# Two attention layers of a four-stage kernel: work moved from VectorE to GpSimd and ScalarE, and a new order of the steps

## The edit

The sine products of turns 0 and 1 go to GpSimd as a step "sin". The square for the variance goes to ScalarE as a step "sq", and the copy of the values as a step "v" there. The first half of the split goes to GpSimd for turns 1, 2 and 3; turn 0's stays on VectorE. AT is new for all steps. In it the split's first half and the whole preparation of turn 1 stand before the last maxima of turn 0, turn 3's split no longer stands in front of the last two maxima of turn 2, and turn 1's "result" and "x" stand before turn 0's splita.

```diff
-        "result": ((440.797,), (480.55,)),
+        "result": ((451.183,), (476.9,)),
-        "x": ((442.223,), (481.01,), (527.88,), (558.87,)),
+        "x": ((453.067,), (477.36,), (529.15,), (551.09,)),
-        "qkvk": ((454.95, 463.065), (492.62, 497.16), (533.26, 535.11), (563.73, 565.53)),
+        "qkvk": ((463.065, 465.282), (491.07, 492.79), (534.01, 535.19), (555.95, 557.75)),
-        "last": ((473.917,), (506.65,)),
+        "last": ((475.35,), (500.07,)),
-        "splita": ((475.35,), (508.29,), (537.11,), (566.76,)),
+        "splita": ((479.16,), (501,), (535.71,), (558.27,)),
-        "splitb": ((474.46,), (507.81,), (538.2,), (566.28,)),
+        "splitb": ((479.29,), (510.82,), (542.31,), (568.44,)),
+        "sin": ((464.29, 465.66), (491, 492.72)),
+        "sq": ((470.49,), (496.78,)),
-        "v": ((472.983,), (513.49,), (535.55,), (589.99,)),
+        "v": ((488.67,), (503.35,), (541.14,), (573.22,)),
         "top", first and last of each turn:
-            482.81 .. 505.75,  515.63 .. 536.4,   545.31 .. 573.24,  574.96 .. 593.32
+            486.17 .. 509.25,  510.87 .. 532.42,  545.21 .. 566.87,  568.5 .. 587.45
-        "yk": ((523.55,), (554.51,), (595.1,), (608.63,)),
+        "yk": ((525.34,), (546.73,), (590.25,), (603.35,)),
...
     def pool_step(pool, i, step, n):
...
+        elif step == "sin":
+            pool.wait_ge(*qkv_kept(i, n + 1))
+            pool.wait_ge(*split_made_a(i - 1, 0))
+            if i == 1 and n == 0:
+                pool.wait_ge(*done.V0)
+            r2, qk = products[i % 2][1][:, n], qkv[:, n, 0:QK[False] * D]
+            for z in range(2):
+                v = lambda ap: ap.rearrange("p (h d z) -> p h d z", h=QK[False], z=2)
+                s = table[False]["sin"][:, n].rearrange("p (d z) -> p d z", z=2)[:, :, z]
+                last = pool.tensor_tensor(v(r2)[:, :, :, z], v(qk)[:, :, :, 1 - z], bc(s, 1, QK[False]), ALU.mult)
+            last.then_inc(sin_made.sem, 1)
+        elif step == "splita" and i > 0:
+            pool.wait_ge(*prep_step[causal](i % B, PREP_STEPS[causal]))
+            pool.wait_ge(*qk_made(i - 1, PAIRS // 2))
+            pool_splits_a[i].eng = pool
+            split_parts(nc.gpsimd, pool_splits_a[i], i, 0).then_inc(split_made_a.sem, 1)
...
     def act_step(act, i, step, n):
...
+        elif step == "sq":
+            act.wait_ge(*rot_prep(i, PREP_STEPS[False] - 4))
+            nc.scalar.activation(products[i % 2][1], products[i % 2][0], ACT.Square).then_inc(sq_made.sem, 1)
+        elif step == "v":
+            act.wait_ge(*qkv_kept(i, 2))
+            act.wait_ge(*o_made(i - 1, 0))
+            if i == 0:
+                act.wait_ge(values_cleared, 3)
+            copy(V_pad[:, i % 2, :, 0:KV[causal], 0:D], heads(qkv[:, :, QK[causal] * D:QKV[causal]], KV[causal])).then_inc(v_padded.sem, 1)
...
     def dve_step(dve, i, step, n):
...
         elif step == "rope" and n == 2:
+            dve.wait_ge(*sin_made(i, 2))
             prep(tt(t1, t1, t2, ALU.add))
...
         elif step == "rope":
-            prep(tt(t2, t1, t1, ALU.mult))
+            dve.wait_ge(*sq_made(i, 1))
             prep(red(hvar[:], heads(t2, qk_n), op=ALU.add, axis=X_AXIS))
...
-        elif step == "splita":
+        elif step == "splita" and i == 0:
```

More of the change, by code:

```diff
@@ L1034, in head_attention @@
     values_cleared, rows_made = m.sem("values_cleared"), m.sem("rows_made")
-    PREP_STEPS, TAIL_STEPS, SPLIT_STEPS, TOP_STEPS = {False: 33, True: 8}, {False: 8, True: 3}, {False: 9, True: 11}, 4
+    PREP_STEPS, TAIL_STEPS, SPLIT_STEPS, TOP_STEPS = {False: 28, True: 8}, {False: 8, True: 3}, {False: 9, True: 11}, 4
     (out_ready, out_made, out_read, var0_made, var_made, var2_made, rstd0_made, rstd_made, rstd2_made, xh_made, xT_made, xT_kept, qkv_made,
-     qkv_kept, hvar_made, hstd_made, rot_prep, cau_prep, split_made_a, split_made_b, v_padded, qk_made, qk_kept, s_made, top_made,
+     qkv_kept, hvar_made, hstd_made, rot_prep, cau_prep, sin_made, sq_made, split_made_a, split_made_b, v_padded, qk_made, qk_kept, s_made, top_made,
      top_part, top_split, topT_made, topT_kept, sT_made, p_made, o_made, o_kept, ot_made, att_made, attf_made, attT_kept, y_made, y_read,
@@ L1040, in head_attention @@
         out_ready=1, out_made=1, out_read=1, var0_made=1, var_made=1, var2_made=1, rstd0_made=1, rstd_made=1, rstd2_made=1, xh_made=1,
-        xT_made=1, xT_kept=1, qkv_made=2, qkv_kept=2, hvar_made=1, hstd_made=1, rot_prep=PREP_STEPS[False], cau_prep=PREP_STEPS[True],
+        xT_made=1, xT_kept=1, qkv_made=2, qkv_kept=2, hvar_made=1, hstd_made=1, rot_prep=PREP_STEPS[False], cau_prep=PREP_STEPS[True], sin_made=2, sq_made=1,
         split_made_a=1, split_made_b=1, v_padded=1, qk_made=PAIRS, qk_kept=PAIRS, s_made=PAIRS, top_made=H,
@@ L1051, in head_attention @@
     AT = {
-        "whole": ((440.045,), (475.29,)),
-        "wflip": ((441.57,), (476.61,)),
-        "result": ((440.797,), (480.55,)),
-        "x": ((442.223,), (481.01,), (527.88,), (558.87,)),
[L1056 to L1060, removed]
@@ L1061, in head_attention @@
-        "qkvk": ((454.95, 463.065), (492.62, 497.16), (533.26, 535.11), (563.73, 565.53)),
[L1062 to L1065, removed]
-        "v": ((472.983,), (513.49,), (535.55,), (589.99,)),
-        "last": ((473.917,), (506.65,)),
+        "whole": ((443.715,), (474.4,)),
@@ new lines, in head_attention @@
+        "wflip": ((448.255,), (476.01,)),
+        "result": ((451.183,), (476.9,)),
+        "x": ((453.067,), (477.36,), (529.15,), (551.09,)),
+        "x1": ((454.95,), (484.36,)),
+        "xh": ((456.833,), (487.66,), (531.17,), (553.11,)),
+        "rad": ((458.717,), (488.08,)),
+        "xT": ((458.99,), (487.89,), (531.37,), (553.31,)),
+        "r0": ((444.99,), (478.54,)),
+        "r1": ((454.3,), (485.89,), (529.58,), (551.52,)),
+        "qkvk": ((463.065, 465.282), (491.07, 492.79), (534.01, 535.19), (555.95, 557.75)),
@@ L1068, in head_attention @@
+        "qkv": ((462.5, 463.87), (489.53, 491.45), (533.01, 534.19), (554.95, 556.64)),
+        "xTkeep": ((460.83,), (487.67,), (531.15,), (553.09,)),
+        "rope": ((466.103, 466.925, 467.747, 468.568, 471.23), (492.34, 493.43, 494.59, 496.08, 498.41), (534.45, 535.63), (557.05, 558.19)),
[1 row of a table added]
         "qk": (
[4 rows of a table removed]
[4 rows of a table added]
         ),
         "s": (
[4 rows of a table removed]
[4 rows of a table added]
         ),
         "topT": (
-            (490.37, 494.64, 500.48, 508.48),
-            (521.42, 525.26, 533.36, 539.13),
-            (551.22, 557.66, 564.69, 576.29),
@@ L1084, in head_attention @@
-            (580.95, 585.67, 591.76, 596.05),
+            (495.78, 501.49, 509.66, 512.01),
+            (520.64, 523.71, 527.34, 534.69),
+            (552.53, 558.44, 566.93, 569),
+            (577.17, 582.32, 584.88, 589.78),
         ),
         "sT": (
[4 rows of a table removed]
-        ),
[L1092 to L1096, removed]
-        ),
-        "o": ((518.19, 520.23), (550.29, 551.8), (586.67, 589.09), (604.69, 606.02)),
@@ L1099, in head_attention @@
-        "att": ((522.15,), (553.17,), (591.51,), (607.35,)),
-        "y": ((523.23,), (554.13,), (594.78,), (608.31,)),
-        "splita": ((475.35,), (508.29,), (537.11,), (566.76,)),
-        "top": (
[4 rows of a table removed]
-        ),
-        "ok": ((519.16, 521.2), (550.85, 552.18), (587.05, 589.47), (605.07, 606.4)),
-        "yk": ((523.55,), (554.51,), (595.1,), (608.63,)),
-        "xdone": ((527.34,), (558.33,)),
-        "root": ((471.61,), (504.96,)),
-        "keep": (
[4 rows of a table removed]
-        ),
[4 rows of a table added]
+        ),
+        "pv": ((504.67, 510.99, 515.21, 519.1), (528.67, 534.83, 536.56, 540.31), (566, 571.34, 577.99, 580.66), (587.36, 591.55, 593.77, 597.35)),
@@ new lines, in head_attention @@
+        "o": ((520.78, 522.13), (541.99, 543.32), (583.47, 585.02), (598.81, 600.14)),
+        "att": ((523.46,), (544.79,), (587.11,), (601.47,)),
+        "y": ((524.42,), (545.75,), (589.33,), (602.43,)),
+        "last": ((475.35,), (500.07,)),
+        "splita": ((479.16,), (501,), (535.71,), (558.27,)),
+        "top": (
[4 rows of a table added]
+        ),
+        "ok": ((521.76, 523.11), (542.97, 544.3), (584.45, 586), (599.79, 601.12)),
+        "yk": ((525.34,), (546.73,), (590.25,), (603.35,)),
+        "xdone": ((528.61,), (550.55,)),
@@ L1118, in head_attention @@
+        "root": ((471.61,), (498.46,)),
+        "keep": (
[4 rows of a table added]
+        ),
+        "v": ((488.67,), (503.35,), (541.14,), (573.22,)),
         "topkeep": (
[L1119 to L1122, removed]
+            (495.41, 501.24, 509.29, 511.78),
+            (520.27, 523.58, 527.35, 534.86),
+            (554.09, 558.07, 566.56, 570.42),
+            (577.35, 582.26, 585.39, 590.22),
@@ L1123, in head_attention @@
         ),
         "exp": (
[4 rows of a table removed]
[4 rows of a table added]
         ),
```

(41 more changed lines are left out.)

## The computation

```
# third stage: q, k, v of 16 heads; after the turn, q and k are normalized per head
q, k, v = heads(ln(x) @ q_w + q_b), heads(ln(x) @ kv_w + kv_b)
out_r = xr * fr - xi * fi            # xr, xi: even and odd features
out_i = xr * fi + xi * fr
q, k  = layer_norm(turned q, k over the 8 features of a head) * ln_w + ln_b
x     = layer_norm(x + softmax(q @ k.T / sqrt(8)) @ v @ out_w + out_b)
# fourth stage, its attention: 16 heads for q, 4 for k and v
h = rmsnorm(x);  q, k = rope(h @ Wq), rope(h @ Wk);  v = h @ Wv
h = clip(x + softmax(causal(q @ k.T / sqrt(8))) @ v @ Wo)
```

## The kernel as it stood

| | |
|---|---|
| measured, median of 3 | 750.81 us |
| the profiled execution: its own time; span of its slowest core | 747.61 us; 745.7 us |
| mean granted TensorE clock, that core | 0.916 |
| VectorE's first copy of turn 0's q, k, v; its last operation of turn 3 | starts 537.4 us; starts 683.19 us |
| VectorE busy in 545-565, 565-585, 585-605 us | 18.37, 16.71, 16.44 us |
| TensorE busy in the same stretches; granted clock | 9.70, 14.49, 14.43 us; 0.68, 0.67, 0.79 |
| VectorE busy in 605-625, 625-645, 645-665 us | 14.65, 15.85, 11.98 us |
| GpSimd busy in 545-565, 565-585, 585-605 us | 6.79, 4.62, 10.45 us |
| GpSimd busy in 605-625, 625-645, 645-665 us | 9.76, 7.80, 7.01 us |
| sine products of the rotary turns on VectorE (L1488) | 8 of 0.286 us |
| square of the turned q and k on VectorE (L1499) | 0.680 and 0.691 us |
| copy of the values on VectorE (L1513) | 2 of 0.278 us, 2 of 0.190 us |

### One profiled run, no edit

The page is one execution under the profiler, slowest core; times in us unless marked ns, Lnnn a source line. Parts: engine busy times, 40 slices in busy tenths (PEclk is TensorE's granted clock), DMA queues, the critical chain, the costliest instruction groups (busy, mean ns, idle before and its releaser), DMA issues. The chain is left out here.

```text
span 745.7 us, 16770 instructions; the slowest of 8 cores (741.3 to 745.7 us)
## 1 busy us (share of the span) xinstructions
PE 612.4 (82%) x6021; PEld 387.9 (52%) x6056; DVE 595.3 (80%) x1222; ACT 471.3 (63%) x981; POOL 437.4 (59%) x509
## 2 busy tenths in 40 slices
PE   9206569999999999999999999998747688694994
PEld 6206236665666565656565656565524244352563
DVE  3998589898989899989998999888688886752545
ACT  2020469797979797978888888987534665462220
POOL 4000798978887888888888879797122525420000
PEclk9757799999999999999999999999985799996898
DMA  6600101010601061107010601000510000000000
GB/s 157 198 0 0 43 20 51 1 51 1 185 15 52 1 169 29 51 1 196 6 48 14 185 22 32 25 26 2 169 53 1 2 1 2 2 2 0 1 1 15
DMA packets 34388, 34.10 MB, mean 46 GB/s; under 512 B 6529, under 2 KB 26754, under 8 KB 34306
## 3 DMA queue, kind: packets, MB, share of 16 engines
q1 hardware_dynamic: 33584, 32.69, 15.6%
q10 hardware_dynamic: 722, 0.35, 0.3%
HBM read 21.75 MB, written 0.26 MB: 30 GB/s over the span
## 5 line engine op out<-in xcount | busy, mean ns | idle before, releaser
L672 POOL TENSOR_TENSOR stack_t<-stack_qc,stack_sinq 128x256 f32<-128x256 f32 x192 | 145.9, 781 | 49.5 <-ACT stack_qc L701 49.5
L666 POOL TENSOR_TENSOR stack_rn<-stack_ss,all_neg_half 128x8 f32<-128x8 f32 x96 | 162.6, 1694 | 12.9 <-DVE stack_ss L875 12.9
L764 PE MATMUL stack_q_ps<-early_wqk,stack_XT 128*128 128x512 f32 x192 | 106.5, 641 | 1.8 <-DVE stack_qk L894 1.8
L716 ACT COPY early_QT<-stack_tr_ps 64x256 f32<-64x256 f32 x192 | 70.6, 368 | 45.0 <-PE stack_tr_ps L776 39.7
L875 DVE TENSOR_REDUCE stack_ss<-stack_sq 128x8 f32<-128x512 f32 x96 | 65.0, 678 | 9.8 <-ACT stack_sq L697 9.8
L697 ACT ACTIVATE stack_sq<-stack_q_ps 128x512 f32<-128x512 f32 x96 | 58.3, 607 | 21.4 <-PE stack_q_ps L764 21.3
L776 PEld LDWEIGHTS stack_tr_ps<-all_first_ident,stack_qk 128*128 128x128 f32 x384 | 45.2, 143 | 48.4 <-DVE stack_qk L894 28.9
L776 PE MATMUL stack_tr_ps<-all_first_ident,stack_qk 128*128 128x128 f32 x384 | 61.2, 283 | 9.1 <-DVE stack_qk L894 8.7
L789 PE MATMUL stack_s_ps<-early_KT,early_QT 128*64 128x64 f32 x1536 | 55.6, 226 | 10.8 <-ACT early_KT L718 6.9
L677 POOL TENSOR_TENSOR stack_t<-stack_t 128x512 f32<-128x512 f32 x48 | 61.1, 1273 | 3.6 <-DVE stack_t L883 1.8
L701 ACT COPY stack_qc<-stack_q_ps 128x512 f32<-128x512 f32 x96 | 57.1, 595 | 3.0 <-PE stack_q_ps L764 1.4
(11 more groups left out here) (308 smaller groups left out, 1423.5 us busy)
## 6 DMA issues: line engine op xcount, KB each, us to landing
stack_V<-stack_V SPq DMA_DIRECT2D x24, 384.0 KB, 3.4
early_wqk<-in_wqkv SPq DMA_DIRECT2D x12, 512.0 KB, 6.4
early_wv<-in_wqkv SPq DMA_DIRECT2D x6, 512.0 KB, 8.2
early_wo<-in_wo SPq DMA_DIRECT2D x6, 512.0 KB, 10.3
early_w<-in_w SPq DMA_DIRECT2D x6, 341.0 KB, 8.8
stack_V<-stack_V SPq DMA_DIRECT2D x24, 64.0 KB, 3.1
early_w<-in_w SPq DMA_DIRECT2D x6, 192.0 KB, 6.7
early_wqk<-in_moe_w_g SPq DMA_DIRECT2D x1, 1024.0 KB, 9.1
```

Source lines behind the costliest of these rows:

```text
L666: pool.tensor_tensor(rn[:, n, :], ss[:, n, :], neg_half[:, 0:8], ALU.pow).then_inc(rn_made.sem, 1)
L672: last = pool.tensor_tensor(o, x, s, ALU.mult)
L716: copy(QT[rows, 2 * g:2 * g + 2, 4 * t:4 * t + 4, h, :], tr_ps[rows, 0:2, :].rearrange("p c (w x) -> p c w x", x=W))
L764: mm(bank(i, step, n)[:], hT(n % 2), wqk[:, p, n // 2].rearrange("p c n -> p (c n)"), start=True, stop=True) \
```

## On the chip

The edit hardly moved the run time (+0.44%).

The changed kernel took 755.20 us (median of 20 runs, 749.39 to 816.43) against 751.95 us for the kernel before in the same comparison (747.97 to 822.78): a ratio of 1.0044, 95% interval 1.0024 to 1.0063, slower by 0.44%. The profiled execution of the changed kernel took 754.94 us, its span is 753.1 us.

A forecast was written before the change was run, and what follows sets the result against it. It took a loop, not one engine, as the bound: scores need the previous pair's maxima, held in VectorE's fixed order. 7 + 5 - 3 - 3.5 - 0.5 = 5 us saved, 750.8 to 745.8 us; range 740.5 to 751.0 in 8 of 10.

The forecast's parts named there:

- The gap between turns 0 and 1 gives 7 us: Between turn 0's last and turn 1's first maxima: with turn 1's split moved ahead, 7 us saved of 9.2.
- The stretch between turns 2 and 3 gives 5 us: From 639.95 to 651.29 us, with one pair of maxima held behind the split: 5 us saved of 11.3.
- Turn 0 starts 3 us later: Turn 0's split stands behind turn 1's result and first norm, its rope behind more of the stack: 3 us lost.
- Turn 0's own length does not change: Turn 0's stretch of maxima: the forecast sum had no term for a change in its length.
- Turn 2 waits 3.5 us for turn 0's result: Turn 2's preparation hangs on turn 0's result, so about 3.5 us of the first gap's gain is lost waiting.
- A half split on GpSimd costs 1.5 us more than on VectorE: Half split alone on the path: 6.5 us on GpSimd against about 5, so 1.5 us longer, while maxima run beside it.
- GpSimd doing both halves in series could make every turn late (754 us): Strongest way to end slower: 13 us a turn on GpSimd, turns 1 to 3 each 2 us later; slower by over 0.5%: 0.12.
- The tail grows by 0.5 us: After the last maxima: the tail gets 0.5 us longer.

## Review

### Why the prediction was wrong

The prediction was 745.8 us, a gain of 5 us. The kernel took 755.2 us against 752.0, ratio 1.0044 (1.0024 to 1.0063). The main cause is that the new order starts turn 0 late and lengthens it, and turn 2 can't start before turn 0's result is through the output projection, norm, qkv and split. Turn 0's last maxima end 8.2 us later (584.1 to 592.3), turn 2's first come 6.2 us later (620.0 to 626.2). The 8.6 us by which turn 1 follows closer on turn 0 are lost whole, since turn 1 ends where it did (613.5 and 613.6), and the 5.3 us won behind turn 2's start don't make up for its 6.2. With the new order alone, all work on its old engines, the kernel took 761.9 us, ratio 1.0166 (1.0096 to 1.0236), and turn 2 began at 631.3 us. The step that failed is the price of turn 0's delay and of the wait for its result, 3 and 3.5 us set against 7 us won, by which turn 2 would start half a microsecond earlier than before; it started 6.2 us later. Step by step:

- *The gap between turns 0 and 1 gives 7 us.* Right in kind: 9.2 us became 0.6, 8.6 won.
- *The stretch between turns 2 and 3 gives 5 us.* Right: turn 2 with the gap behind it took 24.0 us for 29.3, 5.3 won.
- *Turn 0 starts 3 us later.* The mechanism was right and the size too small: 5.4 us (560.5 to 565.9; 4.5 in the repeat). Two things add up. VectorE gets to turn 0's first qkv 4.8 to 5.6 us later, behind more of the stack. And with turn 1's result copy and first norm in front of turn 0's split and its second norm in front of the first maxima, it is 11.7 us from turn 0's reciprocal to its first maxima, for 10.1. The products taken off VectorE gave about the second amount back. With that copy and the norms cut to one element each, the same stretch took 10.2 us, and the median core took 743.25 us for 745.8. But three of the six cores read had no gain (746.6 to 746.8 us), and the three that had one were granted a clock of 1.00 in 585 to 605 us for 0.80 to 0.85, so that an early delay is carried to the end is not shown by it.
- *Turn 0's own length does not change.* The sum had no term for it, and it grew by 2.6 us. With turn 1's preparation on VectorE cut down, turn 0 lost about 1 us of that and the median core went to 744.3 us, again by a gain on those cores only whose clock was 0.97 or more in 585 to 605 us. The rest goes together with a granted clock of 0.50 to 0.59 in 565 to 585 us where the cores before had 0.67 to 0.78, and it was not isolated; filler matmuls just before the turn brought the clock up ahead of it (0.97 on one core), but not in it (0.52), and turn 0 stayed at 26.5 us.
- *Turn 2 waits 3.5 us for turn 0's result.* This is the term that the sum missed by most: the gap between turns 1 and 2 grew by 6.4 us (6.4 to 12.8). The late start and the longer turn 0, 8 us together, come out here, behind a turn 1 that has itself moved only slightly.
- *A half split on GpSimd costs 1.5 us more than on VectorE.* The stretch with turn 2's split, from its rotation to its first maxima, did get longer, 7.1 us to 9.1 (8.7 when the kernel ran again), but not by the choice of the engine. With turn 2's first half back on VectorE it took 8.9 us, and with the new order alone and all first halves on VectorE 8.9 too. With that half back, both engines split from the same moment, VectorE's half took 6.05 us where it had 4.0 before, and nothing was gained (cores 745.45 for 745.7 us). The Trainium skill, page "SBUF — State Buffer", section "Who interferes with whom", states that VectorE and GpSimd share a port pair that one of them locks for a whole instruction, and that a VectorE instruction with two SBUF inputs contends with a GpSimd instruction that reads SBUF. The trace agrees in kind: with GpSimd's half begun together the two subtracts with two SBUF inputs took 0.60 us each, where they had 0.57 and 0.43 with GpSimd's half begun 1.6 us later. The casts between them took 1.29 us for 0.76.
- *GpSimd doing both halves in series could make every turn late (754 us).* Not what happened in the new order. It is real in the old one: with the moves alone, the gap before turn 3 was 7.5 us for 2.5 and turn 3 took 21.2 us for 16.7, ratio 1.0202 (1.0088 to 1.0316).
- *The tail grows by 0.5 us.* It did not (24.7 to 24.6); turn 3 itself took 1.1 us more.

By the medians: 5.4 + 2.6 - 8.6 + 0.7 + 6.4 - 3.8 - 1.5 + 1.1 - 0.1 = 2.2 us at the experts' first compare in the profiled executions; over all executions, cores at a granted clock of 0.90 or more end 1.1 to 1.5 us later. The rest of the measured 3.3 us, about 2, goes with cores, mostly in pairs, that were granted a clock of at most 0.81 from about 590 to 675 us (752.6 us for 745.7). Such cores appeared in 12 of 17 compared executions of the changed kernel there; the other 5 had a median of 750.2 us, no more than the kernel before (750.8). The level showed neither in the profiled execution of the same kernel on another chip, nor in that of a kernel that differed only in the engine of one half split. Whether the change provoked it stays open, as the cores of the kernel before were not recorded in that comparison.

What is shown: that the order alone costs 10.3 us and the moves give 9.2 of it back, and, by the waits in the traces, that turn 2's start hangs on turn 0's result. On all cores read in the new order, with any of the edits, turn 2's first maxima came 33 to 36 us after turn 0's last. What each part of turn 0's delay costs at the end was read from the traces, not isolated: an edit that moved turn 1's result and first norm behind the split left the first maxima where they were (565.7 us), and the gains of the two kernels with work left out go together with a higher clock.

### What to carry to other kernels

In a loop of turns where a turn needs the result of the turn before last, count the start and the length of that earlier turn as part of the path: here the steps moved forward to close the gap to the next turn delayed the turn in front of it, and that came out as a wait one turn later. Write down, for each turn, when its first and its last step on the binding engine come, and follow the dependence to the turn after next before adding up gaps. Work moved to another engine and the order that makes room for it are one change; either alone may be far worse than both or neither.

### What the runs showed of the hardware

- Two equal chains of small float and bfloat16 operations, one half on VectorE and the other on GpSimd, ran nearly in step when they began together: 6.05 us on VectorE, for 4.0 us when GpSimd's chain began 1.6 us later, and 6.66 us on GpSimd for 6.1 us with VectorE idle. Row maxima from PSUM took 1.28 to 1.29 us with GpSimd busy or not.
- A granted clock of at most 0.81 on two pairs of cores, in 605 to 625 us (0.76 to 0.81) and in 645 to 675 us (0.81), where the others had 0.91 to 0.93 and then 0.97 to 1.00: 208 matmul records in 20 us where another core had 246, with TensorE busy all the time on both.
- Work on TensorE just ahead of a loosely filled stretch raised its clock only while it ran: on one core 0.97 in 555 to 565 us, 0.52 in the 20 us that followed, where TensorE was busy 58% of the time.
- With small parts of VectorE's work left out, the cores of one execution fell into two groups by the granted clock in 585 to 605 us: 0.97 to 1.00 ended at 739.9 to 743.6 us, 0.78 to 0.85 at 746.4 to 748.7 us.
